# Thirteen held expert outputs in place of six in a graph and mixture-of-experts kernel

### What is the reference?

```python
x = x + gnn(_layernorm(x), edge_weight, ..., src, dst)
# gnn: agg = segment_sum(v[src] * edge_weight[:, None], dst)
#      h = relu(LN(agg_h @ w1.T + b1)); h = relu(LN(h @ w2.T + b2))
x = x + ffn(_layernorm(x)[None], ...)[0]
# ffn: top 2 of 8 experts, each token:
#      y = gelu(xe @ W1 + b1) @ W2 + b2 ; out = (weights * selected y).sum
```

### What was edited?

Thirteen outputs are held in place of six, out of evenly spaced tiles (3, 9, 15, 22, ... 78 in place of 7, 21, 35, ... 77). The first six are added back at the same beats as before. The seven new ones are loaded from beat 18 behind the start of the last node tiles on, and each is added half a beat behind the add of expert tile 88, 90, ... 100.

```diff
-HELD = 6
+HELD = 13
+IN_CHAIN = 6
...
         self.held = [early[(2 * n + 1) * len(early) // (2 * HELD)] for n in range(HELD)]
-        self.held_beat = [last + 4 + 4 * n for n in range(HELD)]
+        first = self.SURE - (HELD - IN_CHAIN) * 2 - 1
+        self.held_beat = [last + 4 + 4 * n for n in range(IN_CHAIN)] + [self.spots[first + 2 * n].add + 0.5 for n in range(HELD - IN_CHAIN)]
...
             def bring_back(k):
-                yield ET + 0.5 + k
+                yield ET + 0.5 + k if k < IN_CHAIN else plan.beat[-1] + 12 + k
```

### What does the profiler show before the change?

One profiled execution on the slowest core, in us unless ns is written; L12 is line 12 of the kernel. 1 busy time (PEld: TensorE's weight loads), 2 busy tenths in 40 slices (PEclk: granted clock), 3 DMA queues, 4 the chain that ended last, 5 costly groups with the idle time before them and its releaser, 6 DMA issues.

```text
span 2434.0 us, 41125 instructions
## 1 busy us (share of the span) xinstructions
PE 2033.7 (84%) x9940; PEld 1615.1 (66%) x9940; DVE 1301.7 (53%) x4835; ACT 649.4 (27%) x1576; POOL 1712.9 (70%) x1728
## 2 busy tenths in 40 slices
PE   0678777788988888888888888988888988898897
PEld 0344445577767677676677677777777777677786
DVE  6355454565466456455566456556454566455411
ACT  4101002123223223222123223323323233223442
POOL 0777777777777777777777777777777777776222
PEclk9777888889989999999989999999999999988999
DMA  9954545657766766766666766766766776766663
GB/s 314 306 166 133 157 139 175 170 172 207 222 201 181 212 203 199 212 186 206 180 188 199 213 198 201 237 196 192 228 185 205 201 215 179 213 202 198 172 206 92
DMA packets 227213, 478.46 MB, mean 197 GB/s; under 512 B 42528, under 2 KB 141984, under 8 KB 221216
## 3 DMA queue, kind: packets, MB, share of 16 engines
q0 software_dynamic: 92592, 225.96, 35.1%
q1 hardware_dynamic: 134384, 249.80, 31.3%
HBM read 427.40 MB, written 96.12 MB: 215 GB/s over the span
## 4 chain that ended last, share of the span: by engine, by line
PE 39%; POOL 21%; DMA 15%; issue 11%; DVE 9%; SPq 2%; ACT 1%; ACTq 0%; DVEq 0%; POOLq 0%
POOL gathered L590 20%; PE window L681 13%; DMA gathered<-normed_nodes,src_sb 13%; PE up L777 9%; PE down_bank L788 8%; PE node L723 3%; DVE select L924 2%; PE node L705 2%; POOL out L622 2%; DVE n_stats L974 1%; DMA sorted_rows<-rows 1%; PE node L757 1%; PE node L737 1%; PE node L715 1%; PE node L731 1%
## 5 line engine op out<-in xcount | busy, mean ns | idle before, releaser
L590 POOL DMA_INDIRECT gathered<-normed_nodes,src_sb x1612 | 1540.4, 956 | 544.2 <-issue 504.3
L681 PE MATMUL window<-gathered,select 128*128 128x256 f32 x3224 | 1004.0, 429 | 269.7 <-DMA gathered<-normed_nodes,src_sb 194.4
L924 DVE TENSOR_SCALAR select<-const,rel_sb,wgt_sb 128x128 f32<-128x128 f32 x1612 | 546.1, 364 | 848.4 <-PE window L681 802.2
L681 PEld LDWEIGHTS window<-gathered,select 128*128 128x128 f32 x3224 | 610.0, 209 | 522.7 <-issue 298.0
L777 PEld LDWEIGHTS up<-xt,w_now 128*128 128x128 f32 x3296 | 421.9, 204 | 53.3 <-ACT xt L531 43.2
L777 PE MATMUL up<-xt,w_now 128*128 128x128 f32 x3296 | 431.8, 288 | 23.2 <-ACT xt L531 23.2
L788 PE MATMUL down_bank<-w_all,hid_t 128*128 x1648 | 396.9, 384 | 9.9 <-ACT hid_t L542 5.3
L788 PEld LDWEIGHTS down_bank<-w_all,hid_t 128*128 128x128 f32 x1648 | 311.1, 192 | 65.7 <-issue 25.8
L542 ACT ACTIVATE hid_t<-up,small 128x128 f32<-128x128 f32 x824 | 235.3, 369 | 314.2 <-PE up L777 303.5
L622 POOL DMA_INDIRECT out<-y_sb,goes_to x97 | 154.8, 1596 | 137.0 <-DVE y_sb L1169 101.8
L531 ACT ACTIVATE xt<-xt_bank,small 128x128 f32<-128x128 f32 x206 | 83.4, 454 | 419.2 <-issue 245.7
(11 more groups left out here) (166 smaller groups left out, 1365.4 us busy)
## 6 DMA issues: line engine op xcount, KB each, us to landing
w_now<-expert_w SPq DMA_DIRECT2D x103, 1024.0 KB, 6.5
expert_queues<-sorted_rows SPq DMA_DIRECT2D x360, 130.0 KB
gathered<-normed_nodes,src_sb POOLq DMA_INDIRECT x1612
x_in<-expert_queues SPq DMA_DIRECT2D x103, 130.0 KB, 3.9
bias<-expert_b SPq DMA_DIRECT2D x103, 128.0 KB
sorted_rows<-rows SPq DMA_DIRECT2D x45, 260.0 KB, 3.6
w_all<-expert_w SPq DMA_DIRECT2D x8, 1024.0 KB, 17.2
w_all<-x SPq DMA_DIRECT2D x7, 896.0 KB, 11.8
```

The costliest lines, as they stand in the source:

```text
L590: pool.indirect_dma_start(gathered[:, n % RING, :], None, x_scratch, bass.IndirectOffsetOnAxis(ap=src_sb[:, n:n + 1], axis=0)).then_inc(s_ ...
L681: nc.tensor.matmul(window[i % 2][:, 0:D], select[:, n % SELS, :], gathered[:, n % RING, :], start=(n % WINDOW == 0), stop=(n + 1 == edge_s ...
L924: dve.tensor_scalar(select[:, n % SELS, :], iota, rel_sb[:, n:n + 1], wgt_sb[:, n:n + 1], ALU.is_equal, ALU.mult).then_inc(s_select, 1)
```

### What were the times without the change?

| what | value |
|---|---|
| time, median of 3 runs | 2436.71 us (2433.94 to 2438.51) |
| profiled execution, its own time | 2435.75 us |
| profiled execution, span of the trace | 2434.0 us |
| PE busy | 2033.7 us (84%) |
| GpSimd (POOL) busy | 1712.9 us (70%) |
| VectorE busy | 1301.7 us (53%) |
| ScalarE busy | 649.4 us (27%) |
| last gather starts | 2230.2 us |
| last scatter-add starts | 2422.75 us |

### What was predicted before the run?

The prediction took GpSimd to set the pace up to the last edge tile and TensorE in the tail. From 2436.7 us it took 13.4 for removed adds and added 2.3 at the end: 2425.6 us, between 2420.5 and 2432.

### What happened to the run time?

About level: a run takes 0.35% more time than it did.

The changed kernel took 2445.08 us (median of 10 runs, 2439.71 to 2448.62) against 2436.61 us (10 runs): ratio 1.0035, 95% interval 1.0027 to 1.0043. It is 8.5 us slower. The profiled execution is the fastest of the ten: 2439.71 us, span 2437.9 us, 3.9 us more than the span before. So the trace accounts for 3.9 us of the 8.5; how the slower executions differ from it is not shown.

A forecast was written before the change was run, and what follows sets the result against it.

The forecast's parts named there:

- three per two tiles want 14.5 us and have 15.0: Tail: adds following at once start 4.8 us apart, so the second tile's add comes about 2 us late, the next on time.
- the way to slower: Tail: landings beside weight loads take 5.03 us, three adds 19.7 us against 15.0, ending at 2456 us; slower had chance 0.04.
- With two output buffers VectorE hardly feels it: Tail: although every second tile's add comes about 2 us late, two output buffers keep VectorE almost unaffected.
- seven adds less: Gather stretch: seven scatter-adds of 1.61 us plus 0.30 us issue leave GpSimd's path, so the tail starts 13.4 us earlier.
- The end term, +2.3 us: End of the tail: only the last add's delay shows, 2425.0 against 2422.75, adding 2.3 us.
- The added stores and loads: SyncE stores seven outputs in the gather stretch and seven 128 KB loads are added; the sum gave them no time.

### Why was the prediction wrong?

The forecast was 2425.6 us, faster by 11 us, and the kernel became slower by 8.5 us: 2445.1 against 2436.6.

**The main cause.** Every scatter-add into the output waits until the one before it has landed, and seven more of them were put into the tail (expert tiles 86 to 102, behind the last edge tile), where 1 MB of weights is still being loaded for most of the tiles. Three adds per two tiles then take about 19 us, for which TensorE needs 15, and the chain of adds becomes the pace of the tail. From tile 88 to tile 96 the trace shows 76.2 us against 59.8, and from tile 86 to the last 138.9 against 116.8: 22.1 us lost, more than the 18.0 us by which tile 86's add came earlier. Two runs pin it. With the seven adds sent to another tensor, so that no tile's add waits for their landing, the same work and bytes took 2418.6 us against 2434.2 for the kernel before beside it. With the chain of adds whole and the weight loads of the tail cut from 1 MB to 64 KB, it took 2423.6. Both are needed for the loss: the serial chain, and the loads that stretch its links.

**The step that failed: "three per two tiles want 14.5 us and have 15.0".** The forecast let the longer chain of adds fit into the time that TensorE takes for two tiles, with half a microsecond to spare. It took the time from one add to the next, 4.8 us, from an idle gap of 3.3 us in the trace before, behind an add that started at 2265.41. The add behind that started at 2270.25 and left a gap of 5.03 us, so that the next started 6.6 us behind it. An earlier held add of the same group left an even longer gap, 5.67 us, and the next add started 7.3 us behind it; the forecast took 5.03 us for the longest. GpSimd's timeline of the kernel before:

```profile
2248.88 1.60 POOL L639 DMA_INDIRECT out<-gathered,held_to  x1 [3.19 <-DMA out<-gathered,held_to]
2256.15 1.58 POOL L622 DMA_INDIRECT out<-y_sb,goes_to  x1 [5.67 <-DMA out<-gathered,held_to]
...
2265.41 1.58 POOL L639 DMA_INDIRECT out<-gathered,held_to  x1 [3.08 <-DMA out<-gathered,held_to]
```

SyncE's timeline of that kernel has the difference between the adds at 2265.41 and 2270.25:

```profile
2268.01 0.38 SPq L416 DMA_DIRECT2D w_now<-expert_w  x1
```

This 1 MB load came 2.6 us behind the first of them, whose successor started 4.8 us behind it; the second started 2.2 us behind the load, while it was still running. The size of 4.8 us is right for an add alone: with the loads made small, three adds fit into 15.1 us. With a 1 MB load issued 1.1 to 1.2 us behind an add, the next add starts 6.4 to 7.9 us behind it. The margin was half a microsecond on 15 us and rested on one row, while the gap of 5.03 us was put into the way to slower: 3 x 6.6 = 19.7 us per two tiles. That is what happened, as a mechanism nearly to the number (19.0 from tile 92 to 94), and slower had a chance of 4%. Its time of 2456 us was too high: the four groups among the weight loads, tiles 88 to 96, lost 16.4 us (76.2 against 59.8), and the three from tile 96 to the last lost 4.5 us (46.5 against 42.05).

**Why the tail before did not show it.** There GpSimd waited 5.9 us for VectorE behind each add, and a landing within that time leaves no mark. The run with the seven adds left out, where a small instruction waited for each landing, made it visible: 3.8 us mostly, and 6.1 us for the one with loads issued 0.5 us ahead of it and 3.5 us behind it. So one add per tile, 7 to 8 us apart, mostly slips in between the loads, which took about 5 us each. An extra add has no such gap left: in the changed kernel the held add at 2308.52 started 2.7 us behind a load, and the next add came 6.5 us behind it.

**It locks in.** In the program the load of a tile's rows waits until the add six tiles back has landed, and SyncE issues its loads in order, so that the next weight load stands behind it. In the kernel before, the adds were early enough: between 2300 and 2390 us SyncE's queue waited for TensorE alone, and the weight load at 2331.22, for one, came 2.85 us behind an add, when most of that was done. In the changed kernel the adds fell behind (6.5 to 7.4 us from one to the next between 2308 and 2343 us), and from 2342.50 on SyncE waited for an add to land six times, 31.8 us in all. The landing that releases the row load is also the one for which the next add waits: the row load was issued at 2342.50, the add started at 2342.53, and the weight load came at 2343.60, 1.1 us behind the add. The same follows at 2350, 2361, 2369 and 2380 us. No row load waits for the landing of a held add, and the adds behind those, at 2356.85 and 2375.74, have no weight load beside them and take 4.7 and 4.6 us. This is read from the traces and the program; it was not tried by itself.

**"With two output buffers VectorE hardly feels it" failed with it.** Ten times VectorE's wait ended with the landing of an add, 76 us in all, though much of that it would have waited for TensorE anyway: its whole idle time before this instruction rose from 111.1 to 124.8 us. TensorE waited for VectorE four times, 10.5 us. From tile 88's add to the last TensorE stood idle 6.5 + 14.8 = 21.3 us, against 2.3 us before; the other 10.8 us are the very end, where its last product was done at 2416.1 us and three adds were still to come. With short links (weight loads made small) TensorE waited 0.7 us for VectorE, so two buffers were enough and were not the cause.

**That seven adds less would let the last gather start 7 x 1.91 = 13.4 us earlier was right in kind and 1.8 us too large.** It started 11.6 us earlier. The rest is small change: the idle time before the gathers grew by 0.9 us in all, and the remaining 69 adds among them took about 0.01 us more each. The first add of the tail (tile 86) came 18.0 us earlier in the profiled run, 12.5 to 15.9 us in the three variants that also took seven adds out of the gather stretch; why that part varies was not looked into.

**The end term, +2.3 us** for the last held add ahead of the last two tiles' adds, was of the right order where the links were short: with small weight loads, tiles 86 to 102 took 118.65 us against 116.8, +1.8. The added stores and loads, held to be free, cost nothing visible: with the seven late adds left out and the stores and loads kept, the kernel took 2424.8 us against 2434.2.

The Trainium skill ("DMA: Bandwidth & Descriptors", section "Queues, rings and completion order") states that each DMA engine takes turns between the queues it has work for, a packet at a time. By that rule an add from GpSimd's queue shares the engines with SyncE's load while both have packets left, and the traces agree: 3.8 us to landing without a load beside it, 6.1 us with. That this sharing is the whole reason is not shown.

### What carries over to other kernels?

A unit that is idle for 80% of a stretch may still have no room for one more link of a serial chain: cost such work by the time from one link to the next under the traffic of that stretch, not by busy time, and not by a gap from a quieter one. Where a landing is hidden behind another wait, its time is unknown; a small instruction that waits for it makes it visible. Before adding to a chain, see whether the added links could have a destination of their own: the same bytes outside the chain cost the tail nothing here. And when the margin of a sum is 3% and one gap in the same view already breaks it, the other outcome deserves a real chance.

### What did the runs show of the hardware?

- A scatter-add of 128 rows of 1 KB from GpSimd landed 3.8 us after its start, of which 1.54 us were GpSimd's; a dependent one started 4.4 to 4.7 us after the first where no load was issued beside it, and up to 6.8 us beside a row, a bias and a small weight load.
- With a 1 MB load from SyncE issued 1.1 to 1.2 us behind the add that became 6.4 to 7.9 us (five adds). With loads at other distances it varied: 4.4 us for one with the load 1.7 us behind, 7.1 and 7.4 us for two with it 0.1 and 0.6 us behind, 6.1 us for one in the run with nine outputs held, with it 2.8 us behind.
- The load lost little: 5.2 to 6.3 us to landing in the changed kernel's tail (median 6.1), against 4.8 to 5.5 us (median 5.0) in that of the kernel before.
- The same add outside the chain, started 0.3 us behind another, cost the tail nothing: 116.2 us for its last 16 intervals against 116.8. The single link beside it did grow, to 9.3 us in one group.
